# Scaling constants of a fused attention and expert kernel: divided anew among VectorE, ScalarE and GpSimd, and the first expert pair staged in parts behind the root

### What is the reference?

```python
def tok(x, w, b):                       # keep 88 of 125
    scores = einsum('bnd,do->bn', x, w) + b[0]
    _, idx = top_k(scores, 88)
    return take_along_axis(x, idx[:, :, None], axis=1)

def attn(x, ...):                       # 12 heads of 16
    h = fq_act(x @ fq_weight(w_qkv, sw_qkv).T + b_qkv, s_a1)
    q, k, v = split(h)
    a = log_int_softmax(fq_act(q @ k.T * Dh ** -0.5, s_attn), s_attn)
    o = fq_act(a @ v, s_a2)
    return fq_act(o @ fq_weight(w_proj, sw_proj).T + b_proj, s_a3)

def ffn(x, ...):
    t = x * rsqrt(mean(x * x) + 1e-5) * scale
    vals, idx = top_k(t @ gate_w.T + gate_b, 4)
    w = softmax(vals) / 4
    y = einsum('tei,eih->teh', swiglu(einsum('th,ehf->tef', t, w1) + b1), w2) + b2
    return x + einsum('teh,te->th', y, full(w, idx)) * 4

h = tok(x); h = h + attn(layernorm(h)); h = h + ffn(layernorm(h))
```

### What was edited?

ACT loads the table of the root at its start, by a root of one column whose result nothing uses. The weights are brought to whole numbers by ACT behind the second evacuation of gathered tokens, no longer by DVE, and are widened one quad sooner. The constants are divided: the reciprocals stay with DVE in the ranking; the rows of ones, the scales and biases of queries, keys and values, and the experts' scales go to POOL, behind its last choice of tokens, the router's constants behind the first low halves; the twenty constants of the scores go to DVE between the first and the second cast of the first quad; the projection's and the routing's constants go to slots 1 and 2 of DVE. The first pair of experts is staged by ACT no longer ahead of the root but in parts behind the first split, behind the first quad's quantization, and behind the first scores. The second normalization moves ahead of DVE's casts.

```diff
@@ -412,7 +412,7 @@
         TURN_AT, GATE_AT, RANK_AT, COUNT_AT, SPREAD_AT, WORDS_AT, WEIGH_AT = 2, 4, 5, 6, 7, HEAD + 1, 20
         ROUTE_CONSTS = 38
-        WIDEN_AT = 3
+        WIDEN_AT = 2
         def by_half(full):
@@ -685,7 +685,42 @@
                     pool.tensor_copy(vq[r][:, 2 * h + b, :, 0:DH],
                                      v8[0:MAIN, 2 * h + b, :].rearrange("p (h d) -> p h d", d=DH)).then_inc(s["v_cast"], 1)
+            pool_chain = [0]
+            def follow(ins):
+                pool_chain[0] += 1
+                ins.then_inc(s["pool_chain"], 1)
+                pool.wait_ge(s["pool_chain"], pool_chain[0])
+            def constants():
+                pool.memset(one_row[:, :], 0.0)
+                follow(pool.memset(one_of[:, :], 0.0))
+                for p in (64, 96):
+                    follow(pool.memset(one_row[p:p + 1, :], 1.0))
+                for p in (0, 64, 96):
+                    follow(pool.memset(one_of[p:p + 1, :], 1.0))
+                pool.tensor_scalar(one_ws[:, :], one_row[:, :], WS, None, ALU.mult)
+                pool.wait_ge(s["small_loaded"], 16 * 21)
+                pool.wait_ge(s["inv_ready"], 2)
+                pool.tensor_scalar(qkA[:, :], qkA[:, :], inv[:, 0:1], 1.0 / XS, ALU.mult, ALU.mult)
+                pool.tensor_scalar(qkB[:, :], qkB[:, :], inv[:, 0:1], None, ALU.mult)
+                pool.tensor_scalar(vA[:, :], vA[:, :], inv[:, 0:1], 1.0 / XS, ALU.mult, ALU.mult)
+                pool.tensor_scalar(vB[:, :], vB[:, :], inv[:, 0:1], None, ALU.mult)
+                follow(pool.tensor_scalar(fs[:, :], fs[:, :], WS, None, ALU.mult))
+                pool.sem_inc(s["consts"], 1)
+            def router_constants():
+                pool.wait_ge(s["extra_loaded"], 16 * 5)
+                pool.tensor_scalar(extra[:, 0:E], extra[:, 0:E], fs[:, 0:1], None, ALU.mult)
+                pool.tensor_scalar(extra[:, E:2 * E], extra[:, E:2 * E], fs[:, 1:2], None, ALU.mult)
+                follow(pool.tensor_scalar(extra[:, 2 * E:], extra[:, 2 * E:], WS, None, ALU.mult))
+                pool.sem_inc(s["extra_scaled"], 1)
+            constants()
             low_x(0)
+            router_constants()
             low_x(1)
             low_extra()
             pool.wait_ge(s["extra_low"], 3)
@@ -756,9 +791,20 @@
         @block.scalar
         def _(act):
+            act.wait_ge(s["zeroed"], 8)
+            act.activation(rs[:, 1, 0:1], zrow[:, 0:2].bitcast(F32), ACT.Sqrt)
+            def whole_weights():
+                act.wait_ge(s["inv_ready"], 2)
+                act.wait_ge(s["nat_loaded"], 32)
+                for j in range(6):
+                    act.activation(w_i8[:, j, :], w_nat[:, j, :], ACT.Identity, scale=isw_n[:, j:j + 1]).then_inc(s["nat8"], 1)
+                for j in range(2):
+                    act.activation(wp_i8[:, j, :], wp_nat[:, j, :], ACT.Identity, scale=isw_n[:, 6 + j:7 + j]).then_inc(s["nat8"], 1)
             def widen_weights():
-                act.wait_ge(s["zeroed"], 8)
                 act.wait_ge(s["nat8"], 8)
                 act.activation(w_wide[:, :, 0:C], w_i8, ACT.Copy).then_inc(s["nat_wide"], 1)
                 act.activation(w_wide[:, :, C:256], w_i8[:, :, CA:C], ACT.Copy).then_inc(s["nat_wide"], 1)
@@ -821,15 +867,11 @@
             for q in range(NQ):
                 act.wait_ge(s["gathered"], q + 1)
                 act.activation(xsel[:, 3 * q:3 * q + 3, :], xsel_ps[q % 2], ACT.Copy).then_inc(s["evac_x"], 1)
+                if q == WIDEN_AT - 1:
+                    whole_weights()
                 if q == WIDEN_AT:
                     widen_weights()
             take_weights()
-            act.wait_ge(s["consts"], 1)
-            high_extra()
-            scale_bias(160, 0)
-            scale_w1(0)
-            high_bias(0, 0, 0)
-            high_w1(0, 0)
             act.wait_ge(s["var1"], 1)
             act.activation(rs[:, 1, :], rs[:, 0, :], ACT.Sqrt).then_inc(s["root1"], 1)
@@ -847,6 +889,8 @@
             def quant_scores(n):
                 act.wait_ge(s["scores_ready"], n + 1)
+                if n == 0:
+                    act.wait_ge(s["kf_ready"], 1)
                 act.activation(u_all, s_all, ACT.Identity, scale=k(K_UQ)).then_inc(s["u_ready"], 1)
             def high_rows(q):
@@ -884,12 +928,17 @@
                 act.activation(xsel[:, n, :], xsel[:, n, :], ACT.Identity, scale=rs[:, 1, n:n + 1],
                                bias=rs[:, 0, n:n + 1]).then_inc(s["base_ready"], 1)
+            high_x(0)
             act.wait_ge(s["consts"], 1)
-            high_x(0)
+            scale_bias(160, 0)
+            scale_w1(0)
             for c in range(6):
                 quant_qk(0, c, 3 + c, first_ps[c])
             high_x(1)
+            high_extra()
+            high_bias(0, 0, 0)
             quant_scores(0)
+            high_w1(0, 0)
             def slot(st, n, q):
                 i, nxt = st % 3, st // 3 + 1 < NQ
@@ -1054,18 +1103,14 @@
             dve.wait_ge(s["shift_loaded"], 16)
             dve.tensor_scalar(scoreb[:, :], score[:, :], sc[0:N, 0:1], None, ALU.add).then_inc(s["score_ready"], 1)
-            def whole_weights():
+            def reciprocals():
                 dve.wait_ge(s["small_loaded"], 16 * 21)
-                dve.reciprocal(inv[:, :], sc[:, 1:5])
-                link(dve.reciprocal(isw_n[:, :], sw_n[:, :]))
-                dve.wait_ge(s["nat_loaded"], 32)
-                for j in range(6):
-                    dve.tensor_scalar(w_i8[:, j, :], w_nat[:, j, :], isw_n[:, j:j + 1], None, ALU.mult).then_inc(s["nat8"], 1)
-                for j in range(2):
-                    dve.tensor_scalar(wp_i8[:, j, :], wp_nat[:, j, :], isw_n[:, 6 + j:7 + j], None, ALU.mult).then_inc(s["nat8"], 1)
-            def constants():
+                dve.reciprocal(inv[:, :], sc[:, 1:5]).then_inc(s["inv_ready"], 1)
+                dve.reciprocal(isw_n[:, :], sw_n[:, :]).then_inc(s["inv_ready"], 1)
+                dve.wait_ge(s["inv_ready"], 2)
+            def score_constants():
                 t0, t1, t2 = kf[:, 10:13], kf[:, 13:16], kf[:, 16:19]
                 ia = inv[:, 1:2]
@@ -1090,30 +1135,16 @@
                 link(dve.tensor_scalar(kf[:, 19:20], sc[:, 1:2], 2.0 ** 111, None, ALU.mult))
                 link(dve.tensor_tensor(k(K_CO), kf[:, 19:20], inv[:, 2:3], ALU.mult))
                 link(dve.memset(k(K_TINY), TINY))
-                link(dve.memset(one_row[:, :], 0.0))
-                for p in (64, 96):
-                    link(dve.memset(one_row[p:p + 1, :], 1.0))
-                link(dve.tensor_scalar(one_ws[:, :], one_row[:, :], WS, None, ALU.mult))
-                link(dve.tensor_scalar(qkA[:, :], qkA[:, :], inv[:, 0:1], 1.0 / XS, ALU.mult, ALU.mult))
-                link(dve.tensor_scalar(qkB[:, :], qkB[:, :], inv[:, 0:1], None, ALU.mult))
-                link(dve.tensor_scalar(vA[:, :], vA[:, :], inv[:, 0:1], 1.0 / XS, ALU.mult, ALU.mult))
-                link(dve.tensor_scalar(vB[:, :], vB[:, :], inv[:, 0:1], None, ALU.mult))
-                link(dve.memset(one_of[:, :], 0.0))
-                for p in (0, 64, 96):
-                    link(dve.memset(one_of[p:p + 1, :], 1.0))
-                link(dve.tensor_scalar(fs[:, :], fs[:, :], WS, None, ALU.mult))
-                dve.wait_ge(s["extra_loaded"], 16 * 5)
-                link(dve.tensor_scalar(extra[:, 0:E], extra[:, 0:E], fs[:, 0:1], None, ALU.mult))
-                link(dve.tensor_scalar(extra[:, E:2 * E], extra[:, E:2 * E], fs[:, 1:2], None, ALU.mult))
-                dve.tensor_scalar(extra[:, 2 * E:], extra[:, 2 * E:], WS, None, ALU.mult).then_inc(s["extra_scaled"], 1)
-                dve.memset(kf[:, 20:21], 0.0).then_inc(s["consts"], 1)
-            def late_constants():
+                dve.memset(kf[:, 20:21], 0.0).then_inc(s["kf_ready"], 1)
+            def proj_constants():
                 link(dve.tensor_scalar(pA[:, :], pA[:, :], sc[:, 3:4], inv[:, 3:4], ALU.mult, ALU.mult))
                 link(dve.tensor_scalar(pB[:, :], pB[:, :], inv[:, 3:4], None, ALU.mult))
                 quotient(pB, pA, p_rows)
-                lower_parts(pB, p_rows)
+            def route_constants():
                 dve.wait_ge(s["route_consts"], ROUTE_CONSTS)
                 link(dve.tensor_scalar(tv[:, 0:1], pcol[:, 0:1], float(KEEP), None, ALU.is_lt))
                 link(dve.tensor_scalar(tv[:, 1:2], pcol[:, 0:1], float(MAIN), None, ALU.is_ge))
@@ -1168,13 +1199,10 @@
                                              junk[b % 5][:, 0:N], ALU.is_gt, ALU.add,
                                              accum_out=rank[:, b:b + 1]).then_inc(s["ranked"], 1)
                 if g == 2:
-                    whole_weights()
+                    reciprocals()
                 if g >= 4:
                     stats_x(g - 4)
-            constants()
             for q in range(NQ - 4, NQ):
-                if q == NQ - 1:
-                    quotient(vB, vA, v_rows)
```

(14 more changed lines are left out.)

### Where does the old version spend its time?

The page is one execution under the profiler, slowest core; times in us unless marked ns, Lnnn a source line. Parts: engine busy times, 40 slices in busy tenths (PEclk is TensorE's granted clock), DMA queues, the critical chain, the costliest instruction groups (busy, mean ns, idle before and its releaser), DMA issues.

```text
span 703.5 us, 14439 instructions
## 1 busy us (share of the span) xinstructions
PE 417.2 (59%) x3943; PEld 283.0 (40%) x3943; DVE 579.6 (82%) x1487; ACT 539.4 (77%) x896; POOL 456.3 (65%) x538
## 2 busy tenths in 40 slices
PE   0693525455465463664644632238888999999454
PEld 0241212323233242342332421226667767777353
DVE  3695587887989989989989899877968998898766
ACT  0026249999989989899899997636678889999753
POOL 9760071282564888978879868556777877777700
PEclk9997655555555555555555555557999999999769
DMA  9569999969920031210310100127647676764098
GB/s 188 65 132 274 319 319 305 312 194 278 273 69 7 14 94 39 77 35 21 85 50 0 38 29 27 39 64 142 145 113 145 131 139 123 145 134 99 1 353 308
DMA packets 149614, 93.66 MB, mean 133 GB/s; under 512 B 77122, under 2 KB 143643, under 8 KB 149538
## 3 DMA queue, kind: packets, MB, share of 16 engines
q1 hardware_dynamic: 139266, 75.04, 43.3%
q0 software_dynamic: 10272, 17.70, 7.7%
HBM read 23.61 MB, written 61.24 MB: 121 GB/s over the span
## 4 chain that ended last, share of the span: by engine, by line
ACT 32%; PE 21%; DVE 18%; issue 14%; POOL 6%; DMA 4%; SPq 3%; DVEq 0%; POOLq 0%; ACTq 0%
PE pS L1853 5%; POOL expert_rows L744 4%; PE pX L1869 3%; PE pP L1853 3%; ACT S_sq L955 3%; ACT L955 2%; ACT S_sq L950 2%; ACT S_sq L927 2%; ACT S_u L850 2%; PE pX L1624 2%; ACT S_g L900 2%; ACT pTs L932 2%; SPq L535 2%; DVE S_e L1411 2%; DMA w2s<-expert_rows 2%
## 5 line engine op out<-in xcount | busy, mean ns | idle before, releaser
L744 POOL DMA_INDIRECT expert_rows<-stage,dest x118 | 124.3, 1053 | 38.8 <-issue 34.2
L677 POOL DMA_INDIRECT region<-rows,slots x60 | 67.8, 1130 | 16.3 <-issue 14.8
L1869 PE MATMUL pX<-w2s,stage 128*128 x472 | 59.5, 254 | 10.1 <-ACT stage L985 9.2
L595 POOL TENSOR_TENSOR w1s<-stage,w1s 128x384 f16<-128x384 f32 (+8 forms) x72 | 58.9, 818 | 7.0 <-ACT w1s L817 1.8
L1624 PE MATMUL pX<-arena,WA 128*128 128x384 f16 x86 | 34.4, 502 | 38.7 <-ACT arena L844 28.7
L1745 PE MATMUL pP<-idb,S_p 128*88 128x128 bf16 x192 | 25.8, 316 | 53.1 <-DVE S_p L1368 53.1
L677 POOL DMA_INDIRECT region<-arena,slots x36 | 42.9, 1191 | 13.3 <-issue 8.4
L1869 PEld LDWEIGHTS pX<-w2s,stage 128*128 128x128 f16 x472 | 40.2, 100 | 25.8 <-issue 22.2
L665 POOL CAST arena<-arena 128x384 bf16<-128x384 int8 x42 | 28.2, 684 | 34.1 <-ACT arena L844 34.0
L1772 PE MATMUL pP<-WpT,oq 128*128 128x192 bf16 x72 | 15.1, 344 | 56.5 <-ACT pTs L935 56.5
L714 POOL CAST oq<-o 128x384 bf16<-128x384 int8 x24 | 23.0, 959 | 39.0 <-ACT o L910 39.0
(11 more groups left out here) (437 smaller groups left out, 1716.7 us busy)
## 6 DMA issues: line engine op xcount, KB each, us to landing
region<-zrow SPq DMA_DIRECT2D x45, 800.0 KB
w1s<-expert_rows SPq DMA_DIRECT2D x16, 384.0 KB, 7.2
stage<-in_L_ffn_w_dram SPq DMA_DIRECT2D x24, 192.0 KB
stage<-in_L_ffn_w_dram SPq DMA_DIRECT2D x8, 384.0 KB
w2s<-expert_rows SPq DMA_DIRECT2D x8, 384.0 KB, 11.7
arena<-in_x_dram SPq DMA_DIRECT2D x4, 672.0 KB
expert_rows<-stage,dest POOLq DMA_INDIRECT x118
out_dram<-xsel SPq DMA_DIRECT2D x8, 198.0 KB
```

The source lines that it names most:

```text
L595: pool.tensor_tensor(ws[rows, min(kind + 1, 3), two, to:to + width], st[rows, :, at:at + width], ws[rows, kind, two, to:to + width], ALU.s ...
L677: pool.indirect_dma_start(region_rows, bass.IndirectOffsetOnAxis(ap=slots[q % 3][:, i, m:m + 1], axis=0), rows[q % 3][:, i, :].bitcast(I16 ...
L744: pool.indirect_dma_start(y_dram, bass.IndirectOffsetOnAxis(ap=dest[(st - 7) % 8][:, j:j + 1], axis=0), ysb[b][:, j, :], None, bounds_chec ...
L1869: ins = pe.matmul(y_ps[:, j, :], lhs, w2s[:, kind, bass.ds(k_, 1), :].rearrange("p o f -> p (o f)"), start=n == 0, stop=n == 4)
```

### How long did it take before?

| | |
|---|---|
| time, median of 3 runs | 705.12 us (704.5 to 705.67) |
| the profiled execution's own time | 705.24 us |
| its span | 703.5 us |
| PE / DVE / ACT / POOL busy | 59% / 82% / 77% / 65% |

### What happened to the run time?

The kernel now needs 1.8% less time.

| | before | after |
|---|---|---|
| time, median | 705.16 us | 692.7 us (690.97 to 693.07, 4 runs) |
| ratio | | 0.9819, interval 0.9800 to 0.9838 |
| the profiled execution's own time / span | 705.24 / 703.5 us | 693.07 / 691.3 us |
| DVE / ACT / POOL busy | 82% / 77% / 65% | 83% / 78% / 68% |

The forecast was 694.4 us. The gain is 12.5 us where 10.7 were forecast; direction and range held, the terms of the sum not all.

What follows compares the result with a forecast made beforehand. The prediction took the chain through ACT, then DVE, between the gather and the third attention slot as the bound. The first slot's 14.8 us gain less 4.1 given back made 10.7 of 705.1 us: 694.4 us, range 690.5 to 699.

Steps and rivals of the forecast that it cites:

- Taking work off DVE during the ranking gains nothing: Up to the last gather: PE feeds the gathers without a gap until 57.7 us, so moving whole numbers off DVE gains nothing.
- The root at 61.1 us and 9.6 us gained at the first normalization: Ahead of the slots: root runs at 61.1 behind ACT's weight copies; first normalization moves from 71.5 to about 61.9, gaining 9.6 us.
- The first slot 14.8 us sooner: Start of the first attention slot: gains at the first normalization and from constants ahead of the slot bring it about 14.8 us sooner.
- The 5.8 us for the constants ahead of the slot: Between first scores' quantization (89.8) and first slot: DVE no longer works on projection and routing constants until 95.65; 5.8 us gained.
- the prediction's terms add up to 0.6 us more: Normalization to scores: bias quotient loses 0.6 us, score constants between casts lose 0.8, second tile's split leaving the path gains 0.8.
- what is staged between fits beside DVE's casts: Between first normalization and first scores: staging put there runs beside DVE's casts, with no loss counted.
- not PE: Between the gather of kept tokens and the third attention slot: the chain goes through ACT and then DVE, not PE.
- 4.1 us given back in slots 1 and 2: Ahead of the exponent product: constants of 5.0 and 2.7 us meet idle 2.58 and 1.02, losing 2.4 and 1.7 us.
- The rival: Casts, slots, staging: POOL's constants or later first pair, or DMA fill, eat up the lead; 707 us, chance of slower 0.03.

### Why was the prediction right, and in which terms it was not?

**The main cause.** Before, ACT staged the first pair of experts between the weight copies and the root, and DVE stood idle 7.64 us for the root, on the one chain that leads to the attention slots. With the staging alone moved behind the root, all constants left where they were, the kernel took 695.67 us (ratio 0.985), and DVE's exponent product of slot 3, counted from the last gather, came 9.05 us sooner; the whole change brought it 13.04 us sooner. With the staging alone put back ahead of the root, the changed kernel took 699.79 us instead of 692.7 (its executions from 696.15 to 700.97), DVE waited 9.55 us, and slot 3 came 5.8 us later. The rest is that the first slot no longer waits for projection's and routing's constants: with these alone put back ahead of it the kernel took 696.95 us and slot 3 came 8.78 us sooner than before. That is no more than the 9.05 of the staging alone, so the other parts of the division (whole numbers to ACT, constants to POOL and between the casts) gained nothing that the trace shows while those constants stood there; whether they gain anything without them, no run tells.

**Taking work off DVE during the ranking gains nothing: right for the gathers.** The prediction said so because PE feeds the gathers without a gap. The last gather's evacuation started at 57.70 us before and 57.78 after, although DVE had lost 2.5 us of whole numbers and 7 us of constants; over all kernels it lay between 57.3 and 58.9, so a gain under some 1.5 us could not be seen in one trace. That the statistics end sooner (the variances at 59.6 instead of 63.2 us) counts only once the staging is gone: with the staging moved alone the normalization started 6.4 us behind the last evacuation's start, with the whole change 4.2 us. Those 2.2 us were spent again before the first slot: with projection's and routing's constants still ahead of it, its first maximum stood 29.75 us behind the last gather with all the rest changed, and 29.38 with the staging moved alone.

**The root at 61.1 us and 9.6 us gained at the first normalization: right.** The root started at 61.17 and the normalization at 62.01 instead of 71.52, 9.5 us sooner (9.6 counted from the last gather). The table load of 1.28 us went too: the root of one column at the start took the place of the load that ACT had made there anyway, at 0.79 us in both traces. The Trainium skill's page "ScalarE: Activation LUTs", section "What ACT_TABLE_LOAD costs", gives about 1283 ns for a load whatever the set, and the profile's mean is 1283 ns for every one. It adds about 1380 ns of drain for each switch; in the kernel before, the load began at 69.42 us, 0.02 us after the instruction ahead of it had ended, and the root 1.29 us later, so no such time stood in front of the root; the measurement decides.

**The first slot 14.8 us sooner: 1.0 too much.** It started 13.8 us sooner, counted from the last gather. The 5.8 us for the constants ahead of the slot held. What missed is the way between: from the start of the first normalization to the start of the first scores' quantization the prediction's terms add up to 0.6 us more, and it was 1.6 us more (17.15 us before, 18.72 after). The step that failed is "what is staged between fits beside DVE's casts": ACT's part did fit (it still waited 2.52 us for the scores), but the order also puts POOL's low halves of the second quad beside DVE's casts, and for that the sum had no term. Four casts took 2.25 us in place of 1.16. With POOL held until the casts were done, and nothing else changed, they took 1.16 us, the way was 17.38 us, and the first slot came 1.34 us sooner, that is 15.2 us ahead of the kernel before. The prediction's sentence that the chain here goes through ACT and DVE, "not PE", is too short as well: ACT waited 2.98 us for PE ahead of the first quantization and the 2.52 us ahead of the scores. No term hung on it.

**4.1 us given back in slots 1 and 2: the term most off.** (The first slot is slot 0.) Projection's and routing's constants now stand ahead of DVE's exponent product in slots 1 and 2. The prediction set their 5.0 and 2.7 us against DVE's idle time in front of the product, 2.58 and 1.02 us, and called the rest lost for good. In slot 1 the product's lead over the kernel before did fall, to 11.1 us, but slot 2 took nothing further: the lead was 12.0 there and 12.96 in slot 3, and stayed. With the constants taken out of the slots into idle time of the statistics, slot 3 came 0.75 us sooner: that is their whole cost. The reason stood in the trace before, one step down the chain, on ACT behind the product of slot 1:

```profile
118.64 1.28 ACT L950 ACT_TABLE_LOAD   x1
119.94 1.18 ACT L950 ACTIVATE S_sq<-S_e,kf 128x1056 f32<-128x1056 f32 x1
```

The product had ended at 118.03 (116.71 + 1.32), but its user, the logarithm, started at 119.94, after ACT's copies and its table load. So the product had 1.9 us of room behind it as well as the 2.58 in front; slot 2 likewise (133.11 and 135.03). The 5.0 us (of which 4.5 were taken in slot 1) lie against a room of 4.5, and the 2.7 us (of which 1.9 were taken in slot 2) against 2.9. After the change the same lines read:

```profile
104.82 1.28 ACT L999 ACT_TABLE_LOAD   x1
106.97 1.17 ACT L999 ACTIVATE S_sq<-S_e,kf 128x1056 f32<-128x1056 f32 x1 [0.87 <-DVE S_e L1447]
```

ACT waited 0.87 us in slot 1, and in slot 2 the logarithm followed its load at once. The 0.87 us are not the constants' alone. With the constants in the slots and the first pair staged ahead of the root, 49.99 us pass between the first maximum and slot 3's product; with the constants ahead of the slots and the pair staged late, POOL being through with it before slot 1, 50.0; with the constants in the statistics and the late pair beside the slots, 50.52; with the constants in the slots and the late pair beside them, 51.36. Each by itself fits the room or costs half a microsecond; together they overrun it. That POOL's staging is what costs the half microsecond is read from the traces (the ratio product shown in the last section took 1.97 us in slot 1 instead of 1.24), not tested by a run of its own. The kernel before, with no constants in its slots and the pair staged early, took 50.58: POOL stands there behind the second quad's split, began the pair's low halves only at 91.4 us and was still at them in the first slot, where DVE had

```profile
96.94 1.91 DVE L1340 SCALAR_TENSOR_TENSOR S_w<-S_u,kf,negmx 128x1056 uint16<-128x1056 int8 x1
```

The same operation took 1.32 us in the first slot after. So, counted from the last gather, the lead grew from 13.8 us at the first maximum to 14.4 at the first slot's product and then fell by 1.4 to 13.0.

**Sum.** 13.8 us at the first slot less 0.8 to slot 3 are 13.0 us, where the prediction had 14.8 less 4.1. The two misses, 1.0 us and 3.3 us, point in opposite ways, so the total came closer than its larger term by luck. The measured 12.5 us in time agrees with the trace within what the stretch behind the slots scatters (255.0 to 257.5 us).

**The rival came only in small part.** It was that POOL's chained constants or its later first pair hold up the casts and the slots, or the zero fills by DMA the staging, until the lead is gone. POOL's constants were done at 57.7 us, 5 us before their first user, and the lead of 12.9 us was kept to the end of the slots, so nothing of the fills shows. But POOL's work did stretch DVE's casts and, it seems, cost half a microsecond in the slots.

### What carries over to other kernels?

Look at an engine's order of text where another engine idles for it: work that nobody needs yet, standing in front of a short operation on the chain, costs the other engine's whole wait (here 7.64 us), and moving it behind costs that engine nothing while it has waits further on. When work is put into a steady loop, its room is the idle time in front of the delayed operation plus the time until that operation's result is used; read both before you call the overlap a loss. And when an engine's work moves, ask what other engine's work now runs beside whom: here that took back 1.3 us ahead of the slots. Last, test the parts of a change singly: here moving the staging alone brought most of the gain, and part of the rest nothing that shows.

### What did the runs show of the hardware?

DVE and POOL slowed each other though they worked on different data: four casts 128x384 from int8 to bf16 took 2.25 us with POOL's subtractions beside them and 1.16 us without, POOL's subtraction 0.73 and 0.55 us, and the ratio product of 128x1056 took 1.97 us in slot 1 beside POOL's staging and 1.24 to 1.26 us in slots 2 and 3 without it. This product in the trace after, in slots 1 and 2:

```profile
96.05 1.97 DVE L1390 TENSOR_TENSOR S_ratio<-S_sq,esum 128x1056 uint16<-128x1056 f32 x1
...
111.34 1.24 DVE L1390 TENSOR_TENSOR S_ratio<-S_sq,esum 128x1056 uint16<-128x1056 f32 x1
```

The Trainium skill's page "SBUF — State Buffer", section "Who interferes with whom", says that casts in the two-port modes, and operations of DVE with two inputs in SBUF, share a port pair with GpSimd, and that whichever starts first holds it for the whole instruction while the other waits. The casts' times with and without POOL agree with that, if these casts run in such a mode; whether it is a lock or a sharing of rate, no run here tells.
